# One-hots of a degree count: edge values stored twice and compared in pairs, contiguous columns, a stationary operand of 128 columns

## The diff under test

The innermost four edge columns of the one-hots go: the one-hots of one edge column now lie contiguous. For the comparison each edge value is stored twice side by side, and the numbers are taken in pairs. TensorE's stationary operand is 128 contiguous columns, of which 98 are the column's own and 30 the next one's, or zeros behind the last; the PSUM rows 98 to 127 that this fills are not read. The integer high parts get a region of their own, GpSimd sets the zeros, and TensorE waits for them once.

```diff
--- before.py
+++ after.py
@@ -18,7 +18,7 @@
 
 LO = 64
 OH_TILES = 16
-QUAD = 4
+PAIR = 2
 
 
 GROUP = 7
@@ -213,17 +213,18 @@
             assert used[0] <= at_feat + 12 * LO
             return view(used[0] - words, words)
 
-        oh_hi = hist(4 * HI * OH_TILES // 2).bitcast(BF16).rearrange("p (b q j t) -> p b q j t", b=4, j=HI, t=QUAD)
+        OH_HI = OH_TILES * HI + P - HI
+        oh_hi = hist(4 * OH_HI // 2).bitcast(BF16).rearrange("p (b n) -> p b n", b=4)
         at_dst = used[0]
-        oh_lo = hist(4 * LO * OH_TILES // 2).bitcast(BF16).rearrange("p (b q j t) -> p b q j t", b=4, j=LO, t=QUAD)
-        num_hi = hist(HI * QUAD // 2).bitcast(BF16).rearrange("p (j t) -> p j t", t=QUAD)
-        num_lo = hist(LO * QUAD // 2).bitcast(BF16).rearrange("p (j t) -> p j t", t=QUAD)
-        dst_hi = hist(ECOLS // 2).bitcast(BF16)
-        dst_lo = hist(ECOLS // 2).bitcast(BF16)
+        oh_lo = hist(4 * LO * OH_TILES // 2).bitcast(BF16).rearrange("p (b t j) -> p b t j", b=4, j=LO)
+        num_hi = hist(HI // 2).bitcast(BF16).rearrange("p (j u) -> p j u", u=PAIR)
+        num_lo = hist(LO // 2).bitcast(BF16).rearrange("p (j u) -> p j u", u=PAIR)
+        dst_hi = hist(ECOLS).bitcast(BF16).rearrange("p (c u) -> p c u", u=PAIR)
+        dst_lo = hist(ECOLS).bitcast(BF16).rearrange("p (c u) -> p c u", u=PAIR)
 
         dst_i = view(at_dst, ECOLS).bitcast(I32)
         lo_i = view(at_dst + ECOLS, ECOLS).bitcast(I32)
-        hi_i = view(at_dst - ECOLS, ECOLS).bitcast(I32)
+        hi_i = hist(ECOLS).bitcast(I32)
 
         at_b2 = 3 * RW
         at_cmp = at_gt
@@ -419,8 +420,9 @@
 
 
             for q, (t, n) in enumerate([(num_hi, HI), (num_lo, LO)]):
-                pool.iota(t, pattern=[[1, n], [0, QUAD]], base=0, channel_multiplier=0,
+                pool.iota(t.rearrange("p j u -> p (j u)"), pattern=[[1, n]], base=0, channel_multiplier=0,
                           allow_small_or_imprecise_dtypes=True).then_inc(S["numbers"], 1)
+            pool.memset(oh_hi[:, :, OH_TILES * HI:OH_HI], 0.0).then_inc(S["numbers"], 1)
             then(pool.memset(vec_w, 0.0))
             then(pool.memset(mix_bias, 0.0))
             then(pool.memset(noise, 0.0))
@@ -675,8 +677,8 @@
             dve.tensor_scalar(lo_i[0:EP, :], dst_i[0:EP, :], LO - 1, None, ALU.bitwise_and).then_inc(S["dve_step"], 1)
             steps[0] += 2
             dve.wait_ge(S["dve_step"], 2)
-            dve.tensor_copy(dst_hi[0:EP, :], hi_i[0:EP, :]).then_inc(S["dve_step"], 1)
-            dve.tensor_copy(dst_lo[0:EP, :], lo_i[0:EP, :]).then_inc(S["dve_step"], 1)
+            dve.tensor_copy(dst_hi[0:EP, :, :], hi_i[0:EP, :].unsqueeze(2).to_broadcast([EP, ECOLS, PAIR])).then_inc(S["dve_step"], 1)
+            dve.tensor_copy(dst_lo[0:EP, :, :], lo_i[0:EP, :].unsqueeze(2).to_broadcast([EP, ECOLS, PAIR])).then_inc(S["dve_step"], 1)
             steps[0] += 2
             dve.wait_ge(S["dve_step"], 4)
             dve.wait_ge(S["numbers"], 2)
@@ -684,13 +686,13 @@
             def onehots(c, b):
 
                 cols = bass.ds(c * OH_TILES, OH_TILES)
-                quads = OH_TILES // QUAD
-                dve.tensor_tensor(oh_hi[0:EP, b, :, :, :],
-                                  dst_hi[0:EP, cols].rearrange("p (q t) -> p q t", t=QUAD).unsqueeze(2).to_broadcast([EP, quads, HI, QUAD]),
-                                  num_hi[0:EP, :, :].unsqueeze(1).to_broadcast([EP, quads, HI, QUAD]), ALU.is_equal)
-                dve.tensor_tensor(oh_lo[0:EP, b, :, :, :],
-                                  dst_lo[0:EP, cols].rearrange("p (q t) -> p q t", t=QUAD).unsqueeze(2).to_broadcast([EP, quads, LO, QUAD]),
-                                  num_lo[0:EP, :, :].unsqueeze(1).to_broadcast([EP, quads, LO, QUAD]), ALU.is_equal).then_inc(S["onehot"], 1)
+                hi, lo = [EP, OH_TILES, HI // PAIR, PAIR], [EP, OH_TILES, LO // PAIR, PAIR]
+                dve.tensor_tensor(oh_hi[0:EP, b, 0:OH_TILES * HI].rearrange("p (t j u) -> p t j u", t=OH_TILES, u=PAIR),
+                                  dst_hi[0:EP, cols, :].unsqueeze(2).to_broadcast(hi),
+                                  num_hi[0:EP, :, :].unsqueeze(1).to_broadcast(hi), ALU.is_equal)
+                dve.tensor_tensor(oh_lo[0:EP, b, :, :].rearrange("p t (j u) -> p t j u", u=PAIR),
+                                  dst_lo[0:EP, cols, :].unsqueeze(2).to_broadcast(lo),
+                                  num_lo[0:EP, :, :].unsqueeze(1).to_broadcast(lo), ALU.is_equal).then_inc(S["onehot"], 1)
 
             for b in range(4):
                 onehots(b, b)
@@ -1000,14 +1002,15 @@
 
 
             pe.wait_ge(S["zeroed"], 1)
+            pe.wait_ge(S["numbers"], 3)
             zero_b = zeros.bitcast(BF16)
-            pe.matmul(bank[0][0:HI, 0:LO], zero_b[0:EP, 0:HI], zero_b[0:EP, 0:LO], start=True, stop=False)
+            pe.matmul(bank[0][:, 0:LO], zero_b[0:EP, 0:P], zero_b[0:EP, 0:LO], start=True, stop=False)
 
             def count(c, b):
                 pe.wait_ge(S["onehot"], c + 1)
                 for t in range(OH_TILES):
-                    mm = pe.matmul(bank[0][0:HI, 0:LO], oh_hi[0:EP, b, t // QUAD, :, t % QUAD],
-                                   oh_lo[0:EP, b, t // QUAD, :, t % QUAD], start=False, stop=False)
+                    mm = pe.matmul(bank[0][:, 0:LO], oh_hi[0:EP, b, t * HI:t * HI + P],
+                                   oh_lo[0:EP, b, t, :], start=False, stop=False)
                 mm.then_inc(S["onehot_used"], 1)
 
             with pe.Fori(0, 4) as i:
@@ -1027,7 +1030,7 @@
                     count(4 * i + b, b)
             for c in range(CHUNKS - 2, CHUNKS):
                 count(c, c % 4)
-            pe.matmul(bank[0][0:HI, 0:LO], zero_b[0:EP, 0:HI], zero_b[0:EP, 0:LO], start=False, stop=True).then_inc(S["degree"], 1)
+            pe.matmul(bank[0][:, 0:LO], zero_b[0:EP, 0:P], zero_b[0:EP, 0:LO], start=False, stop=True).then_inc(S["degree"], 1)
 
 
             def hidden(t):
```

## The computation

```python
x = x + gnn(layernorm(x), edge_index=[src, dst], noise=node_vec, ...)   # x: 6250 x 256
    # deg = zeros(6250).at[dst].add(1.0)         dst: 100000 edges
    # degree_cent = deg / (6250 - 1), and three features worked out from it
    # out = relu(concat(4 features x 64) @ W1 + b1) @ W2 + b2
x = x + moe(layernorm(x), ...)                  # 8 experts, top 2, 256 -> 512 -> 256, exact gelu
```

## The kernel as it stood

| what | value |
|---|---|
| median of 3 runs | 643.18 us (640.02 to 647.43) |
| profiled execution, its own time | 645.56 us |
| its span | 643.5 us |
| busy over the span | PE 545.2, DVE 492.2, POOL 374.2, ACT 358.3 us |
| high one-hots (L688) | 50 times, 58.3 us, mean 1166 ns |
| low one-hots (L691) | 50 times, 44.9 us, mean 899 ns |
| count products (L1009) | 800 times, 77.7 us, mean 280 ns, overlapping |
| weight loads of L1009 | 800 times, 75.5 us, mean 187 ns, overlapping |

### Its profile

One profiled execution on the slowest core, in us unless ns is written; L12 is line 12 of the kernel. 1 busy time (PEld: TensorE's weight loads), 2 busy tenths in 40 slices (PEclk: granted clock), 3 DMA queues, 4 the chain that ended last, 5 costly groups with the idle time before them and its releaser, 6 DMA issues.

```text
span 643.5 us, 15724 instructions
## 1 busy us (share of the span) xinstructions
PE 545.2 (85%) x4415; PEld 513.9 (80%) x4416; DVE 492.2 (76%) x1200; ACT 358.3 (56%) x791; POOL 374.2 (58%) x325
## 2 busy tenths in 40 slices
PE   3995786599999744798989998999999999899970
PEld 3984786377777744798989998999999999899960
DVE  5999998267778672977877988897887887888830
ACT  0212300155566543476767777787878687778730
POOL 2676770002777777668874565665555557565654
PEclk9999999999999757899998999999999999999995
DMA  7732100823577446356654545454546364445442
GB/s 272 161 110 98 33 1 2 246 95 109 174 218 221 159 134 200 117 133 136 141 86 67 94 75 92 66 91 73 92 73 97 66 98 73 84 74 98 67 48 33
DMA packets 58790, 69.26 MB, mean 108 GB/s; under 512 B 13074, under 2 KB 45019, under 8 KB 58636
## 3 DMA queue, kind: packets, MB, share of 16 engines
q0 software_dynamic: 21344, 27.65, 24.5%
q1 hardware_dynamic: 37420, 41.31, 22.7%
HBM read 32.05 MB, written 36.87 MB: 107 GB/s over the span
## 4 chain that ended last, share of the span: by engine, by line
PE 34%; issue 16%; DMA 16%; POOL 16%; DVE 12%; DVEq 2%; ACT 2%; POOLq 1%; ACTq 1%; SPq 0%
DMA out_dram<-arena,y_row 13%; POOL routed L493 12%; PE bank L1009 8%; PE bank L1118 4%; PE bank L1119 4%; PE bank L1120 4%; POOL out_dram L519 3%; DVE arena L691 3%; PE bank L1135 3%; PE bank L1136 2%; PE bank L1134 2%; PE bank L1051 2%; PE bank L1105 2%; DVE arena L688 2%; DVE htl L921 1%
## 5 line engine op out<-in xcount | busy, mean ns | idle before, releaser
L519 POOL DMA_INDIRECT out_dram<-arena,y_row x112 | 193.5, 1727 | 35.6 <-issue 34.9
L493 POOL DMA_INDIRECT routed<-arena,dest x98 | 101.1, 1031 | 88.3 <-DVE dest L792 58.7
L609 ACT ACTIVATE hbuf<-bank,b1cur 128x256 f32<-128x256 f32 x224 | 99.7, 472 | 88.9 <-PE bank L1120 88.9
L1118 PE MATMUL bank<-xth,w1cur 128*128 128x256 f32 x448 | 131.9, 294 | 18.2 <-DVE xtl L910 17.9
L1134 PE MATMUL bank<-w2h,hth 128*128 x448 | 131.0, 292 | 1.5 <-DVE htl L921 1.5
L1119 PE MATMUL bank<-xtl,w1cur 128*128 128x256 f32 x448 | 129.2, 288 | 0.0
L1120 PE MATMUL bank<-xth,w1cur 128*128 128x256 f32 x448 | 129.1, 288 | 0.0
L1135 PE MATMUL bank<-w2l,hth 128*128 x448 | 126.5, 282 | 0.0
L1136 PE MATMUL bank<-w2h,htl 128*128 x448 | 126.4, 282 | 0.0
L1118 PEld LDWEIGHTS bank<-xth,w1cur 128*128 128x128 f32 x448 | 88.0, 196 | 23.3 <-issue 18.7
L1009 PE MATMUL bank<-arena 125*98 125x64 bf16 x800 | 77.7, 280 | 21.7 <-DVE arena L691 21.7
(11 more groups left out here) (178 smaller groups left out, 916.1 us busy)
## 6 DMA issues: line engine op xcount, KB each, us to landing
xg<-routed SPq DMA_DIRECT2D x56, 259.0 KB, 3.0
arena<-in_x_dram SPq DMA_DIRECT2D x6, 896.0 KB, 6.6
w1r<-in_L_ffn_W_dram SPq DMA_DIRECT2D x2, 2048.0 KB, 12.7
hbuf<-in_L_ffn_W_dram SPq DMA_DIRECT2D x8, 512.0 KB, 3.8
out_dram<-arena SPq DMA_DIRECT2D x7, 512.0 KB, 3.6
routed<-pad_rows SPq DMA_DIRECT2D x9, 259.0 KB, 4.1
out_dram<-arena SPq DMA_DIRECT2D x6, 384.0 KB, 2.6
out_dram<-arena,y_row POOLq DMA_INDIRECT x112, 4.3
```

What stands on the lines that cost most here:

```text
L493: pool.indirect_dma_start(out=routed[:, :], out_offset=bass.IndirectOffsetOnAxis(dest[0:rows, g % RINGS, k, j:j + 1], 0), in_=ring[g % RIN ...
L519: pool.indirect_dma_start(out=out[:, :], out_offset=bass.IndirectOffsetOnAxis(y_row[:, q, h:h + 1], 0), in_=ybuf[:, q % 2, h, :], in_offse ...
L609: act.activation(hbuf[:, b, m, :], bank[2 + 2 * b + m // 2][:, (m % 2) * TILE:(m % 2 + 1) * TILE], ACT.Gelu, bias=b1cur[:, b, m:m + 1]).th ...
L1118: pe.matmul(o, w1cur[:, b, 0, cols], xth[:, b, k, :], start=(k == 0), stop=False)
```

## Timing with the edit

New time over old: 1.0371, so slower.

The changed kernel takes 668.09 us (median of 4 runs, 667.4 to 668.72), against 643.63 us before (median of 4): a ratio of 1.0371, 95% interval 1.0339 to 1.0404. The profiled execution took 667.4 us, its span is 665.4 us.

A forecast was written before the change was run, and what follows sets the result against it. The prediction took VectorE to bound the degree count: 643.2 us less 0.9 for shorter waits for TensorE plus 0.8 for doubled casts gives 643.1 us, forecast as 643 us, between 639 and 648 us.

The forecast's parts named there:

- VectorE bounds the count: In the degree count: VectorE sets the pace, an undisturbed chunk of 2,592 elements taking 1.49 us before and after.
- the two waits of VectorE: VectorE waiting for TensorE, 0.2 us ahead of a comparison and 1.9 us at the count's end; about 0.9 us go.
- The weight load gets quicker: TensorE in the count: 98 ns per 128-column load instead of 187 ns strided; products perhaps 40% faster, mostly hidden behind VectorE.
- The casts: Two doubled casts write 1,600 elements instead of 800, each about 1.0 us instead of 0.57, adding 0.8 us.
- The strongest rival: Runs of two drop VectorE to one element per step: 1.4 us per chunk, 70 us over fifty, about 710 us; chance 7%.
- The same slowing while GpSimd splits weights: In the count: VectorE's chunks are slowed as before while GpSimd splits weights; no change in time expected.
- What follows the count is untouched: Everything behind the degree count keeps its time; the forecast adds or takes off nothing there.

## Review

### Why the prediction was wrong

The prediction was 643 us, range 639 to 648 us, with 86% for a change within 1%; the kernel takes 668.09 us, 3.7% more.

- **VectorE bounds the count: right.** It said that of TensorE's faster products only the two waits of VectorE, 0.2 and 1.9 us, lie on the path. In the count that held: a chunk stayed at 1.49 us, the end wait fell from 1.9 to 1.2 us.
- **The weight load gets quicker: right in kind.** It took 98 ns for 128 columns from another product; measured were 126 ns, against 187 ns before. It put the products perhaps 40% faster: a chunk's sixteen took 1.04 us, against about 1.5 us. With the old one-hots and only the operand widened to 128 columns at a stride of four it is 127 ns, so the width does it, not the contiguous columns. By the Trainium skill (TensorE: Matmul & The Clock Gate, Weight-path perf modes) the fast load is on when there are 128 weights that are not fp32, packed or strided; both runs agree.
- **The casts: right.** It put a doubled cast at 1.0 us instead of 0.57; it takes 0.99 us.
- **The strongest rival: did not happen.** VectorE at one element per step would have given about 710 us. Runs of two keep the pace of two, as the Trainium skill (Vector Engine (DVE) Microarchitecture Reference, Performance modes) has it: 1.49 us a chunk.
- **"The same slowing while GpSimd splits weights": the step that failed.** It expected GpSimd to get in among the comparisons as before, and took VectorE's 0.2 us wait for TensorE as 0.2 us to be gained. That wait was the gap through which GpSimd came in. Before, the first of eight GpSimd subtractions (w2l, L443) stood for 18.8 us behind unbroken comparisons and ended 2 us after the gap; without the gap it stood for 63.8 us, to the end of the count. The comparisons lost their slowing, and the count ended 21 us earlier, which was worth nothing, as the features also need the preparation that GpSimd does behind the subtractions.
- **"What follows the count is untouched": failed with it.** GpSimd's preparation ended at 96.9 us before, with 12.7 us to spare until VectorE needed it at 109.6 us. After the change it ended at 132.9 us; behind it six small DMA issues went ahead of the feature store, which began at 137.17 us instead of 111.72 us. Of these 25.5 us, 21.9 us reached the end of the span in the profiled executions, and the medians differ by 24.5 us.

So the main cause is that a stationary operand of 128 columns lets TensorE keep up, VectorE never waits, and its two-input comparisons keep GpSimd's subtractions out for the whole count. Four variants show it: with the stationary operand cut back to 98 columns and all else of the change kept, 644.45 us (median of 10, ratio 0.9993); with the old one-hots and only the operand widened, 669.45 us (one run); with the kernel before and only four small products moved out of the count, so that TensorE never falls behind, 671.68 us (one run); and with the changed kernel and VectorE made to wait for GpSimd at four places, 644.69 us (median of 10, ratio 1.003). In the two single runs the trace shows the cause itself: the first subtraction stood for 63.0 and 62.9 us.

TensorE's granted clock, which falls to 0.50 in the count after the change, is not the cause: the kernel with the moved products keeps 1.00 throughout the count and loses as much. Nor does the fall lengthen anything that counts. The sixteen products of a chunk take 1.04 us at 28 us of the span (clock 1.00) and at 61 us (0.50), and 0.68 us between 38 and 42 us (1.00); all of it hides behind VectorE's 1.49 us. And of the ten executions of the kernel with four waits, six had a mean clock of 0.891 to 0.898 over the span and four one of 0.951 to 0.955, with medians of 643.9 and 646.3 us.

The Trainium skill (SBUF — State Buffer, SBUF: two separate sides) says that VectorE with two SBUF inputs and a GpSimd operation that reads SBUF share a port pair that one of them holds for a whole instruction. The traces agree as far as one comparison of 0.97 us grows to 2.86 or 3.13 us when a subtraction is in. They show more than a wait of one instruction: a subtraction stood through more than eighty comparisons, about 62 us. That the shared ports are what keeps it out is that page's account; no run here changed the number of inputs.

Open is what decides whether a subtraction that begins among unbroken comparisons gets in. The first, at 22 to 23 us, got in in none of the eight profiled kernels before a gap, a late start, a wait put in for it or the end of the count. Later ones were kept out in some cases (with VectorE made to wait once, ahead of the thirteenth chunk, the third subtraction, begun at 41.17 us, stood for 50.2 us) and not in others (47.74 us in the kernel before: comparison behind it at once 2.83 us). TensorE's slower pace does not explain it alone, since with 128 columns and four waits of VectorE the last pair at 69.03 us got in without one.

### What to carry to other kernels

A small wait of one engine can be what lets another one work. Before a change that takes such a wait away, look for operations that stand far longer than their own kind (18.8 us beside 2.8 us), and for the engine that shares something with them. When VectorE runs two-input operations back to back, give GpSimd's array work its gaps on purpose, at fixed places, or move it; and ask of every preparation how much slack it has, not only whether it is on the chain now. Such gaps are not free: here they took 8.1 us of VectorE's time and brought the kernel back to its old time, not below it.

### What the runs showed of the hardware

- A delay of 0.04 to 0.05 us in the start of one comparison was enough for GpSimd's subtraction to get in (comparisons at 39.74 and 44.09 us in the two kernels with 98 columns and pairs).
- A subtraction of 128x1024 f32 takes 2.34 us with VectorE idle and 2.8 to 3.1 us when it takes turns with comparisons; kept out, it took up to 63.8 us, and the profile counts all of that as busy. POOL's busy time grew from 374.2 to 405.2 us with one small memset more to do.
- A bf16 weight load of 125x128 took 126 ns contiguous and 127 ns at a stride of four; 125x98 took 198 ns contiguous and 187 ns at a stride of four.
- The granted clock fell from 1.00 to 0.50 in the count of the changed kernel, where TensorE was busy for 13 to 14 of 20 us, and stayed at 1.00 where it was busy throughout. In the profiled execution with VectorE made to wait at four places TensorE was busy for less still (7 to 13 of 20 us) and the clock stayed at 1.00 in the count, but six of the ten executions of that same kernel had a mean clock of 0.89 over the span instead of 0.95. So one kernel can go either way; why is open.
